# A graph layer on one core: the order of one-hots, evictions and further units

**Trace summary.** The page is one execution under the profiler, slowest core; times in us unless marked ns, Lnnn a source line. Parts: engine busy times, 40 slices in busy tenths (PEclk is TensorE's granted clock), DMA queues, the critical chain, the costliest instruction groups (busy, mean ns, idle before and its releaser), DMA issues.

```text
span 7867.3 us, 86017 instructions
## 1 busy us (share of the span) xinstructions
PE 5638.6 (72%) x22890; PEld 4144.2 (53%) x22890; DVE 2216.3 (28%) x6194; ACT 1035.7 (13%) x2706; POOL 4640.8 (59%) x4920
## 2 busy tenths in 40 slices
PE   8956666666666677778777787776777777776677
PEld 3444444444444445555555455555556665665556
DVE  8811111111111122222222222223333333333333
ACT  2200000100000011111111111111111111111112
POOL 1166666666666656666666666656555566665554
PEclk9978888888888888888888888888888888888888
DMA  6633334444433444444444444443333333333332
GB/s 188 188 110 115 116 114 117 120 119 116 116 115 115 117 125 122 122 123 121 124 123 118 121 122 121 122 132 92 88 89 92 91 93 92 91 90 88 91 91 66
DMA packets 354391, 888.01 MB, mean 113 GB/s; under 512 B 86234, under 2 KB 179294, under 8 KB 335623
## 3 DMA queue, kind: packets, MB, share of 16 engines
q0 software_dynamic: 232080, 633.91, 27.7%
q10 hardware_dynamic: 114178, 243.16, 10.7%
q1 hardware_dynamic: 7740, 5.99, 0.3%
HBM read 697.11 MB, written 185.60 MB: 112 GB/s over the span
## 4 chain that ended last, share of the span: by engine, by line
PE 39%; another core or an unknown queue 29%; issue 17%; DVE 7%; ACT 4%; ACTq 2%; DVEq 1%; POOL 1%; DMA 1%; SPq 0%; POOLq 0%
PE ps_out L1434 17%; PE ps_y L1405 7%; PE ps_y L1699 4%; PE ps_b L1710 2%; PE ps_tr L1614 2%; PE ps_c L1710 1%; DVE hT L978 1%; DVE r L1289 1%; DVE onehot L1022 1%; PE ps_b L1602 1%; POOL ring L517 1%; PE ps_c L1602 1%; ACT y_stage L533 1%; ACTq L640 1%
## 5 line engine op out<-in xcount | busy, mean ns | idle before, releaser
L517 POOL DMA_INDIRECT ring<-table,gather_idx x4836 | 4592.1, 950 | 2842.0 <-issue 1406.6
L1434 PE MATMUL ps_out<-ring,onehot 128*125 x8400 | 2161.1, 406 | 223.7 <-issue 186.5
L1434 PEld LDWEIGHTS ps_out<-ring,onehot 128*125 128x125 f32 x8400 | 1646.6, 202 | 613.3 <-issue 367.0
L1434 PE MATMUL ps_out<-ring,onehot_more 128*125 x2448 | 776.3, 472 | 876.9 <-DVE onehot_more L1022 640.2
L1405 PE MATMUL ps_y<-W,hT 128*125 128x512 f32 (+1 forms) x2400 | 1105.2, 597 | 149.5 <-issue 87.5
L1434 PEld LDWEIGHTS ps_out<-ring,onehot_more 128*125 128x125 f32 x2448 | 538.5, 232 | 1081.8 <-issue 989.5
L1405 PEld LDWEIGHTS ps_y<-W,hT 128*125 128x125 f32 x2400 | 482.1, 203 | 629.3 <-issue 552.4
L1022 DVE TENSOR_TENSOR onehot<-targets,ps_out 128x500 f32<-128x500 f32 x1050 | 648.0, 671 | 191.5 <-issue 156.4
L849 DVE COPY y_stage<-ps_y 125x512 f32<-125x512 f32 x150 | 103.6, 691 | 1813.8 <-PE ps_y L1405 876.0
L1022 DVE TENSOR_TENSOR onehot_more<-targets,ps_out 128x250 f32<-128x250 f32 x612 | 238.0, 414 | 1265.2 <-remote 700.5
L1699 PE MATMUL ps_y<-hT,big 128*128 128x125 f32 x3200 | 488.1, 307 | 110.9 <-ACT gT L810 88.2
(11 more groups left out here) (193 smaller groups left out, 3621.7 us busy)
## 6 DMA issues: line engine op xcount, KB each, us to landing
table<-y_stage ACTq DMA_DIRECT2D x147, 896.0 KB
ring<-table,gather_idx POOLq DMA_INDIRECT x4836
table<-y_stage ACTq DMA_DIRECT2D x147, 104.0 KB
xn_in<-xn_scratch ACTq DMA_DIRECT2D x100, 125.0 KB
base<-y_stage ACTq DMA_DIRECT2D x100, 125.0 KB
base_in<-base ACTq DMA_DIRECT2D x100, 125.0 KB
x_in<-in_x_dram ACTq DMA_DIRECT2D x75, 125.0 KB
xn_scratch<-xn_in ACTq DMA_DIRECT2D x50, 125.0 KB
```

Of the source, the lines that this page charges most:

```text
L517: nc.gpsimd.indirect_dma_start(ring[0:n, c * D:(c + 1) * D], None, table[l], bass.IndirectOffsetOnAxis(ap=gather_idx[0:n, tile:tile + 1].b ...
L1434: return nc.tensor.matmul(ps_out[w % 2][0:WIN, 0:D], lhsT, ring[:, bass.ds(slot + j * D, D)], start=first, stop=last)
```

**Old kernel.**

- time, median of 3: 7873.68 us (7867.4 to 7896.14)
- the profiled execution's own time: 7869.47 us
- its span: 7867.3 us
- TensorE busy (matmul): 5638.6 us (72%)
- GpSimd busy: 4640.8 us (59%)
- VectorE busy: 2216.3 us (28%)
- ScalarE busy: 1035.7 us (13%)
- mean granted clock of TensorE: 0.85

**Computes.**

```python
def _rgcn_layer(x, W, root, bias, src, dst, seg):
    agg = jax.ops.segment_sum(x[src], seg, num_segments=N_REL * N_NODES)
    agg = agg.reshape(N_REL, N_NODES, -1)
    return jnp.einsum('rnd,rde->ne', agg, W) + x @ root + bias

xn = _layernorm(x)
for l in range(2):                       # layers 0 and 1; layer 2 ends in a sigmoid
    h = relu(_rgcn_layer(h, W[l], ...))
# mixer on xn, its first half beside layer 0, its second half beside layer 1
h1 = layernorm(xn, g, b)
xm = h1 @ Wx + bx                        # the mixer's products
q, k, v = softmax(xm @ Wq), softmax(xm @ Wk), xm @ Wv
fx = (q @ (k^T v)) @ Wo + bo + xn
m = gelu(layernorm(fx) @ W1 + b1) @ W2 + b2
x = x + gnn + (m + fx)
x = x + moe(layernorm(x))                # beside layer 2
```

**Patch.** In layers 0 and 1 VectorE makes the further units' one-hots and those of unit 6 before it evicts group 1 of the products, which stood between units 5 and 6. The one-hots of the next block's first three units stay behind that eviction (and stand ahead of group 4's, as before). TensorE sums the further units ahead of the mixer's products (`mixed` in layer 0, `attention` in layer 1), which stood ahead of them. In layer 2 the calls are written in another way and their order stays.

```diff
--- before.py
+++ after.py
@@ -1082,8 +1082,9 @@
                 def units(w):
                     def step(*which):
                         for i in which:
-                            unit(l, w, i)
-                            if i == STATIC - 1 and w + 1 < NW:
+                            if i < STATIC:
+                                unit(l, w, i)
+                            elif w + 1 < NW:
                                 first_units(w + 1)
                     return step
 
@@ -1109,10 +1110,10 @@
 
             def phase1(cur, prev, step):
                 w = cur[0]
-                step(3, 4, 5)
+                step(3, 4, 5, 6)
                 if prev:
                     evac_y(1, prev, 1)
-                step(6)
+                step(STATIC)
                 if prev:
                     evac_y(1, prev, 4)
                 if w < NW - 1:
@@ -1310,7 +1311,7 @@
                     router(prev)
                     take(prev, range(0, 4))
                     take_b2(prev)
-                step(6)
+                step(6, STATIC)
                 if prev and cur[0] < NW - 1:
                     take(prev, range(4, E))
 
@@ -1512,9 +1513,9 @@
                 unit(5)
                 if prev:
                     products(1, prev, (1, 0))
+                more_units(0, w)
                 if w < NW - 1:
                     mixed(w)
-                more_units(0, w)
                 pe.wait_ge(xnT_ready, w + 1)
                 for k in range(K):
                     nc.tensor.matmul(ps_out[w % 2][0:WIN, 0:D], xnT[:, k, :], root0[:, k, :], start=False, stop=False)
@@ -1635,9 +1636,9 @@
                 unit(5)
                 if prev:
                     products(2, prev, (1, 0))
+                more_units(1, w)
                 if w < NW - 1:
                     attention(w)
-                more_units(1, w)
                 if prev:
                     products(2, prev, (4,))
                 if prev and w < NW - 1:
```

**Estimate beforehand.** GpSimd's gathers were taken to bound layer 0. Gains of about 120 us in layer 0 and 20 us in layer 1, none in layer 2, gave 7874 - 140 = 7734 us; predicted 7735 us, range 7560 to 7885.

**Outcome.** Change in run time: +0.95%.

The changed kernel takes 7946.98 us, the median of 10 runs (7920.14 to 7984.15), the kernel before 7872.59 us (10 runs, 7861.56 to 7896.14). The ratio is 1.0095, 95% interval 1.0076 to 1.0113: slower by 0.95%, 74 us.

The account below looks back on a forecast made before the run.

Parts of the forecast that it names:

- GpSimd bounds what layer 0 can gain: Layer 0: gathers take about 40 us a block; removing GpSimd's other idling wins at most some 370 us over 50 blocks.
- The wait between the two pairs of one-hots: Layer 0: making the first pair some 15 us earlier overlaps the wait; 2 to 3 us a block, about 120 us saved.
- ScalarE wakes at its old moment: Layer 0: TensorE then waits for the mixer's values, both further units already done; about 4.5 us a block saved, not 8.5.
- The eviction of group 1 hides: Later y copy: TensorE has about 2 us of sums and 2 us of mixer and root products before needing that bank.
- Layer 1: TensorE's wait for the further one-hots there is 1.3 us a block; a third of it won, 20 us.
- The other side: Mixer products 4 us later, ScalarE's wake-up behind them: 1.5 us more in each of 50 blocks, 7950 us; slower had 0.13.

**Why the prediction was wrong.**

It forecast 7735 us (7560 to 7885) and gave 0.68 to faster; the kernel takes 7946.98 us against 7872.59 us, 0.95% slower.

**The main cause.** TensorE sums the further units ahead of the mixer's products, and this moved the mixer's products behind a wait. TensorE's signals that work is done often reach the other engines late and together, in a pause of GpSimd's gathers; call that a release. In one block of the kernel before, four signals issued over 3.1 us came within 0.15 us of each other, the first of them 17.4 us after the recorded end of its matmul. Before the change the mixer's products and the first further unit were both issued ahead of one release, and it served both VectorE, which makes the next one-hots, and ScalarE, which copies the mixer's products for the queries, keys and values. Now the mixer's products often come behind the release, and ScalarE sees them only with the next one; TensorE stands ahead of the queries, keys and values, and unit 6, whose first sum frees a slot for GpSimd, stands behind them. With TensorE's order changed alone the kernel took 7956.81 us (ratio 1.0116), with VectorE's alone 7866.65 us (0.9995), and with both and the queries, keys and values put behind unit 6 7869.70 us (1.0005). The stand ahead of them is 219 us of layer 0 in the changed kernel (in 23 of 47 blocks), 13 us before (in one) and 51 us with them behind unit 6. A layer 0 block takes 47.12 us before, 48.46 us changed and 47.47 us with them behind unit 6, and layer 0 ends 63.5 us later than before in the one execution traced, which lost 44 us in all; the medians differ by 74 us. The stands ahead of the products of the block before went with it, from 14 us to 181 us and back to 27 us. How much of the loss each of the two stands makes is not separated. A granted clock of 0.80 in layer 0, from 0.82, could make at most about 0.5 of the 1.34 us a block.

**GpSimd bounds what layer 0 can gain.** It was said that the gathers take about 40 us of a block of 47 us and that only the 7 us of GpSimd's pauses can be won. The reading is right (8.0 us of pauses a block over 2000 us of layer 0), but no run came near that bound, as none gained. The loss shows in the same place: the pauses of 47 blocks went from 366 us to 440 us.

**The wait between the two pairs of one-hots.** This is the step that failed. The prediction took the 16.57 us between them for a delay of VectorE that starts when it has made the first pair, so that making it 15 us earlier would hide it, and built 120 us of gain in layer 0 on that. The wait is for TensorE's semaphore step, which the matmul's row shows as due at 2196 us and which came at 2211.31 us, together with three others and 3.4 us behind the end of GpSimd's last queued gather. With the first pair made early and nothing else changed, TensorE stood at the further units 681 us, against 688 us. The sign was in the rows: ScalarE, which has nothing to do with the one-hots, woke 0.34 us ahead of VectorE, and both waited for TensorE.

**ScalarE wakes at its old moment.** The prediction said that if ScalarE did, TensorE would still be ahead by both further units, 4.5 us a block. No row was given for the 4.5 us, and the condition did not hold, since what ScalarE waits for is now issued later: in one block of the changed kernel the release came at 2537.3 us, the mixer's products were issued at 2547.54 us, and ScalarE woke at 2560.64 us.

**The eviction of group 1 hides.** The prediction said that the later eviction would not hold TensorE up. Right: with VectorE's order alone the ratio is 0.9995 (0.9984 to 1.0005), though TensorE waited for VectorE's eviction 31.1 us in 2000 us of layer 0, from 8.8 us.

**Layer 1.** A gain of 20 us was forecast. Its blocks take 47.91 us, from 48.13 us, but its first block takes longer, and from the first closing sum of the layer to the last it is 2348.4 us against 2355.1 us: 6.7 us less, of the right sign. With VectorE's order alone they take 48.30 us, with TensorE's alone 48.19 us, and with both and the queries, keys and values of layer 0 moved 47.76 us. A small gain that needs both orders may be there; single executions don't settle it.

**The other side.** The prediction named a way to a loss: the mixer's products come later, ScalarE's wake-up falls behind them, TensorE waits at queries and values in most blocks, 1.5 us a block more and 7950 us. In kind this is what happened, with 1.34 us a block in layer 0. But the stands are not small ones in most blocks: they are 9.5 us on average, in 23 of 47 blocks, with as many ahead of the products, which it did not name. Its 1.5 us was not worked out from rows, so that it came so near is in part luck. It had been given the smallest chance, 0.13.

**What to carry to other kernels.**

When two engines that do unrelated work wake within half a microsecond of each other, look for the one engine that both wait for before costing either wait. Count the round trips between engines that a block's order puts one behind the other: issue the first leg of each (here the mixer's products) ahead of the first wait of any, and put what needs the answer behind work that frees buffers for others (here unit 6, which brought the time from 7946.98 to 7869.70 us). An engine that makes its inputs early gains nothing while the buffer for the next input is freed by the same late signal.

**What the runs showed of the hardware.**

The steps by which TensorE tells the others that work is done came up to 17.4 us after the end that its matmuls' rows show in the block read, and then in a row 0.04 to 0.06 us apart (2211.225, 2211.268, 2211.310, 2211.370 us). None of 231 was over 2 us late ahead of the first gather of GpSimd; 1274 of 1849 were where GpSimd stood at its next wait for a slot that TensorE frees with gathers still queued. VectorE's and ScalarE's own steps were never held: none of 506 and none of 189 between 500 and 2700 us of the kernel before. That the queued gathers are the cause was not tried by itself; the runs show only that it goes with them.
